# A scan between expert steps: closing each row in pieces inside the next row's steps

**Trace summary.** The page is one execution under the profiler, slowest core; times in us unless marked ns, Lnnn a source line. Parts: engine busy times, 40 slices in busy tenths (PEclk is TensorE's granted clock), DMA queues, the critical chain, the costliest instruction groups (busy, mean ns, idle before and its releaser), DMA issues. The chain is left out here.

```text
span 3503.3 us, 63003 instructions
## 1 busy us (share of the span) xinstructions
PE 3100.9 (89%) x18320; PEld 2593.7 (74%) x18321; DVE 2332.4 (67%) x3017; ACT 1124.5 (32%) x1933; POOL 599.5 (17%) x678
## 2 busy tenths in 40 slices
PE   5698989896699989989979999998999899899469
PEld 3274646564598988889879889897989788798435
DVE  4514141423689688778859887986886888698535
ACT  2203030312334344334334343433343443343200
POOL 0240000000112112211211121121122111122234
PEclk8799999998799999999999999999999999999789
DMA  9212121211668777768677786876777677687789
GB/s 337 106 49 96 51 96 45 91 56 58 203 166 216 201 186 214 190 196 219 166 212 200 180 210 183 224 165 201 181 207 198 180 214 174 202 216 170 196 269 324
DMA packets 298851, 617.36 MB, mean 176 GB/s; under 512 B 25044, under 2 KB 173012, under 8 KB 260088
## 3 DMA queue, kind: packets, MB, share of 16 engines
q0 software_dynamic: 59264, 273.83, 33.1%
q1 hardware_dynamic: 226424, 317.39, 27.7%
q10 hardware_dynamic: 13056, 25.17, 1.9%
HBM read 363.49 MB, written 252.80 MB: 176 GB/s over the span
## 5 line engine op out<-in xcount | busy, mean ns | idle before, releaser
L996 PE MATMUL ph<-x_hi,w_hi 128*128 128x256 f32 x3944 | 1144.4, 290 | 136.9 <-DVE w_lo L1200 58.3
L996 PE MATMUL ph<-x_lo,w_hi 128*128 128x256 f32 x3944 | 1129.3, 286 | 0.0
L996 PE MATMUL ph<-x_hi,w_lo 128*128 128x256 f32 x3944 | 1129.1, 286 | 0.0
L996 PEld LDWEIGHTS ph<-x_hi,w_hi 128*128 128x128 f32 x3944 | 768.4, 195 | 180.2 <-issue 91.3
L996 PEld LDWEIGHTS ph<-x_lo,w_hi 128*128 128x128 f32 x3944 | 769.6, 195 | 12.1
L996 PEld LDWEIGHTS ph<-x_hi,w_lo 128*128 128x128 f32 x3944 | 769.2, 195 | 0.0
L1245 DVE TENSOR_TENSOR_SCAN h_states<-dA,h_states 128x1024 f32<-128x1024 f32 x256 | 585.1, 2286 | 8.4
L1010 PE MATMUL po<-w_hi,h_hi 128*128 128x512 f32 x980 | 390.8, 399 | 24.2 <-DVE h_lo L1226 24.2
L1010 PE MATMUL po<-w_lo,h_hi 128*128 128x512 f32 x980 | 388.1, 396 | 0.0
L1010 PE MATMUL po<-w_hi,h_lo 128*128 128x512 f32 x980 | 383.0, 391 | 0.0
L1082 ACT ACTIVATE h_hi<-hidden 128x256 fp32r<-128x256 f32 x490 | 203.0, 414 | 474.7 <-DVE hidden L1221 471.7
(11 more groups left out here) (182 smaller groups left out, 3703.7 us busy)
## 6 DMA issues: line engine op xcount, KB each, us to landing
bc<-bc_d SPq DMA_DIRECT2D x130, 1024.0 KB, 5.2
ud_d<-h_states POOLq DMA_DIRECT2D x128, 1024.0 KB, 9.5
w_raw<-in_w SPq DMA_DIRECT2D x336, 256.0 KB, 5.3
ys_d<-og POOLq DMA_DIRECT2D x72, 512.0 KB, 6.3
xin<-in_x SPq DMA_DIRECT2D x8, 1024.0 KB, 9.2
xn_d<-xno ACTq DMA_DIRECT2D x8, 1024.0 KB, 10.4
xnT_d<-xnT ACTq DMA_DIRECT2D x8, 1024.0 KB, 8.5
xn_b<-xnT_d SPq DMA_DIRECT2D x4, 2048.0 KB, 9.2
```

What stands on the lines that cost most here:

```text
L996: last = eng.matmul(ph[RING4[f]][:, n * SLOTS:(n + 1) * SLOTS], w[f][:, at:at + P], x[:, c, :], start=(n == 0 and c == 0 and p == 0), stop ...
```

**Timings so far.**

| | before |
|---|---|
| median of 3 runs | 3502.57 us (3495.71 to 3507.61) |
| profiled execution, its time | 3504.76 us |
| profiled execution, its span | 3503.3 us |
| TensorE matmuls (PE) | 3100.9 us, 89% of the span |
| VectorE (DVE) | 2332.4 us, 67% |
| ScalarE (ACT) | 1124.5 us, 32% |
| GpSimd (POOL) | 599.5 us, 17% |
| DMA | 617.36 MB, mean 176 GB/s |
| scan, L1245 | 256 operations, mean 2286 ns |
| 128x256 multiply, L1216 | 490 operations, mean 411 ns |

**Task.**

```python
x = L0_attn_x                                    # 4 x 1024 tokens x 512, float32
xn = _layernorm(x)
# state-space block: per token a scan over 16 states of 512 channels
deltaA  = exp(delta * A);  deltaBu = delta * u * Bm
h = dA * h + dBu;          y_t = sum over n of h[n] * c[n]      # scan over 1024 tokens
y = ys + u * D
attn = (y * silu(r)) @ W_out + xs
# experts: 8 experts, top 2 of each token, hidden width 1792
ffn = sum over the token's two experts of weight * ((silu(x w1) * (x w3)) @ w2)
out = x + attn + ffn
```

**Patch.** A row no longer has a closing step: the groups are of eight steps, so that there are 64 scan steps, and up to 16 plain steps behind them, of which six have expert work. Each of the eight scan steps of a row also loads an eighth of the previous row's sum and gate factor (128 x 2 x 128 each), multiplies them and stores the product. The arrays in device memory get one more row at the front, row 0, whose sum and gate factor are filled with zeros in the first stage. The last row is closed as a whole after three plain steps. There are four raw weight buffers in place of three. The requests on the SyncE queue stand in another order, and `delta` and `du` are requested there, not on GpSimd's queue, within the last scan step of a row.

```diff
-GROUP = 9
+GROUP = NST // 2
+LATE = 3
@@ first stage, gpsimd
+            for name in ("ud", "sr"):
+                eng.dma_start(d[name][0:1, :, :, :].rearrange("o p c (s n) -> (o p) (c s) n", n=DM),
+                              bcast(zero_row[:, :].unsqueeze(1), [P, 2 * SEQ // DM, DM])).then_inc(ys_filled, 16)
@@ experts_and_scan
-        raw = [sb(f"w_raw{i}", [P, CHUNK]) for i in range(3)]
+        raw = [sb(f"w_raw{f}", [P, CHUNK]) for f in range(WR)]      # WR = 4
+        y_piece = sb("y_piece", [P, 2, PIECE])                       # PIECE = SEQ // GROUP
+        sr_piece = sb("sr_now", [P, 2, PIECE])
@@ sync
-            def body(k, scan, final, plain):
-
-                weights(k, [NF - 1])
+            def body(k, scan):
+
+                weights(k + 1, (3, 0, 1, 2))
                 if scan is None:
-                    weights(k + 1, range(NF - 1))
+                    weights(k + 1, (4, 5, 6))
                     return
                 row, r, j = scan
-                at = (row * (GROUP - 1) + j) * NS + NS
-                for chunks, i in (((0, 1, 2), 0), ((3, 4), 1), ((5,), None)):
-                    if i is not None:
-                        weights(k + 1, chunks)
-                        eng.wait_ge(scan_step, at + done["q", i, 0])
-                        bc_load(row * NST + j * 2 + 2 + i, i)
-                    else:
-                        weights(k + 1, chunks)
+                at = k * NS + NS
+                eng.wait_ge(scan_step, at + done["q", 0, 0])
+                bc_load(row * NST + j * 2 + 2, 0)
+                weights(k + 1, (4,))
+                with eng.If(j > GROUP - 2):
+                    with eng.If(row < ROWS - 1):
+                        eng.wait_ge(scan_step, at + done["p", 1, 0])
+                        load(du, "du", row + 1).then_inc(row_in, 16)
+                        eng.wait_ge(dA_ready, k * 4 + 4)
+                        load(delta, "delta", row + 1).then_inc(row_in, 16)
+                weights(k + 1, (5, 6))
+                eng.wait_ge(scan_step, at + done["q", 1, 0])
+                bc_load(row * NST + j * 2 + 3, 1)
@@ gpsimd, a scan step
+                row, r, j = scan
+                with eng.If(k > 0):
                     outputs(k - 1)
+                    added(k - 1, 1)
+                eng.dma_start(y_piece[:, :, :], before_piece("ud", row, j)).then_inc(y_in, 16)
+                eng.dma_start(sr_piece[:, :, :], before_piece("sr", row, j)).then_inc(y_in, 16)
+                eng.wait_ge(xg_turned, k + 2)
+                eng.sem_inc(pool_sync, 1)
+                gather(k + 2)
+                with eng.If(k > 0):
                     stored(k - 1)
+                add_y(row, k, 0)
+                added(k, 0)
+                eng.wait_ge(y_final, k + 1)
+                eng.sem_inc(pool_sync, 1)
+                eng.dma_start(before_piece("yg", row, j), y_piece[:, :, :]).then_inc(y_out, 16)
+                add_y(row, k, 1)
+                eng.wait_ge(y_out, k * 16 + 16)
+                eng.sem_inc(pool_sync, 1)
@@ vector, after the chunk f == NF - 2 of a scan step
+            def gate_piece(k):
+
+                eng.wait_ge(y_in, k * 32 + 32)
+                flat = lambda v: v[:, :, :].rearrange("p c n -> p (c n)")
+                eng.scalar_tensor_tensor(out=flat(y_piece), in0=flat(y_piece), scalar=0.5, in1=flat(sr_piece),
+                                         op0=ALU.mult, op1=ALU.mult).then_inc(y_final, 1)
```

More of the change, by code:

```diff
@@ L51 @@
 ROWS = BATCH * PAIRS
-GROUP = 9
+GROUP = NST // 2
 PLAIN = 2 * NT - ROWS * GROUP
 NK = ROWS * GROUP + PLAIN
-assert PLAIN > 0 and 2 * (GROUP - 1) == NST
+LATE = 3
+assert PLAIN > LATE and ROWS * GROUP * SLOTS <= 2 * TOKENS * TOP
 EPS = 1e-5
@@ L200, in _ @@
                               bcast(zero_row[:, :].unsqueeze(1), [P, SH, DM])).then_inc(ys_filled, 16)
-            eng.wait_ge(ys_filled, (NT - TOKENS * TOP // SLOTS) * 16)
+            for name in ("ud", "sr"):
+                eng.dma_start(d[name][0:1, :, :, :].rearrange("o p c (s n) -> (o p) (c s) n", n=DM),
+                              bcast(zero_row[:, :].unsqueeze(1), [P, 2 * SEQ // DM, DM])).then_inc(ys_filled, 16)
+            eng.wait_ge(ys_filled, (NT - TOKENS * TOP // SLOTS + 2) * 16)
         @block.scalar
@@ L330, in row @@
         def row(name, b, c, h):
-            return d[name][ds(b * PAIRS + c // 2, 1), :, c % 2, h * HALF:(h + 1) * HALF].rearrange("o p n -> (o p) n")
+            return d[name][ds(b * PAIRS + c // 2 + 1, 1), :, c % 2, h * HALF:(h + 1) * HALF].rearrange("o p n -> (o p) n")
         @block.tensor
@@ L712, in experts_and_scan @@
     HR = 4
+    WR = 4
     RING3 = [0, 1, 2, 0, 1, 2, 1]
+    PIECE = SEQ // GROUP
     RING4 = [f % HR for f in range(NF)]
@@ L765, in experts_and_scan @@
         y_in = sem("y_in")
-        sr_in = sem("sr_in")
         y_added = sem("y_added")
@@ L769, in experts_and_scan @@
         og_free = sem("og_free")
-        yg_free = sem("yg_free")
         bc_in = [sem(f"bc_in{i}") for i in range(2)]
@@ L788, in meta, with all_steps @@
             return eng.value_load(t.meta[0:1, what, ds(k + 1, 1)], min_val=0, max_val=most)
-        def all_steps(eng, body, between=None):
+        def all_steps(eng, body, rows_done=None, last_row=None):
             with eng.Fori(0, BATCH) as b:
@@ L794, in all_steps @@
                     row = b * PAIRS + r
[L795 to L803, removed]
+                    with eng.Fori(0, GROUP) as j:
+                        body(row * GROUP + j, (row, r, j))
+            if rows_done:
+                rows_done()
+            for first, count in ((0, LATE), (LATE, PLAIN - LATE)):
+                with eng.Fori(0, count) as j:
+                    live = meta(eng, 2, ROWS * GROUP + first + j, 1)
+                    with eng.If(live > 0):
+                        body(ROWS * GROUP + first + j, None)
+                if first == 0 and last_row:
+                    last_row()
         @block.sync
@@ L807, in chunk @@
             def chunk(e, h, f):
-                dst = raw[RING3[f]]
+                dst = raw[f % WR]
                 at = h * HM + f * P
@@ L818, in weights, with free @@
                 again = meta(eng, 1, k, 2)
[L819 to L826, removed]
+                with eng.If(again > 0):
+                    e = meta(eng, 0, k, E - 1)
+                    h = meta(eng, 3, k, 1)
+                    for f in chunks:
+                        eng.wait_ge(w_ready, free(k, f))
                         chunk(e, h, f)
-                    with eng.Else():
-                        eng.wait_ge(w_ready, free)
+                with eng.Else():
+                    for f in chunks:
+                        eng.wait_ge(w_ready, free(k, f))
                         eng.sem_inc(raw_in[f], 48)
+            def free(k, f):
+                prev = k * NF + f - WR if f >= WR else (k - 1) * NF + WR + f if WR + f < NF else (k - 1) * NF + f
+                return prev + 1 + 1
             def bc_load(m, i):
@@ L835, in bc_load, with load @@
                               bcast(d["bc"][ds(m, 1), :, :].rearrange("o s n -> o (s n)"), [P, 2 * SEQ])).then_inc(bc_in[i], 16)
-            def body(k, scan, final, plain):
-                weights(k, [NF - 1])
+            def load(buf, name, row):
+                return eng.dma_start(buf[:, :, :], d[name][ds(row + 1, 1), :, :, :].rearrange("o p c n -> (o p) c n"))
+            def body(k, scan):
+                weights(k + 1, (3, 0, 1, 2))
                 if scan is None:
-                    weights(k + 1, range(NF - 1))
+                    weights(k + 1, (4, 5, 6))
                     return
                 row, r, j = scan
-                at = (row * (GROUP - 1) + j) * NS + NS
-                for chunks, i in (((0, 1, 2), 0), ((3, 4), 1), ((5,), None)):
-                    if i is not None:
-                        weights(k + 1, chunks)
-                        eng.wait_ge(scan_step, at + done["q", i, 0])
-                        bc_load(row * NST + j * 2 + 2 + i, i)
-                    else:
-                        weights(k + 1, chunks)
+                at = k * NS + NS
[11 more added lines that the diff above has]
+                bc_load(row * NST + j * 2 + 3, 1)
             e0 = meta(eng, 0, 0, E - 1)
-            for f in range(NF - 1):
-                if f >= 3:
-                    eng.wait_ge(w_ready, before(f, RING3) - NF + 1 + 1)
+            for f in range(NF):
+                if f >= WR:
+                    eng.wait_ge(w_ready, f - WR + 1 + 1)
                 chunk(e0, 0, f)
                 if f == 2:
+                    load(delta, "delta", 0).then_inc(row_in, 16)
+                    load(du, "du", 0).then_inc(row_in, 16)
                     for i in range(2):
@@ L896, in load, with before_piece @@
             def load(buf, name, row):
-                return eng.dma_start(buf[:, :, :], d[name][ds(row, 1), :, :, :].rearrange("o p c n -> (o p) c n"))
```

(115 more changed lines are left out.)

**Estimate beforehand.** The prediction took TensorE to bound the stage at 31.24 us per step. From 3502 us, less 95 (closings), plus 28 (row changes), less 40 (stage end), plus 5 (zero fills), it forecast 3400 us, range 3340 to 3465.

**After the run.** The edit saved 4.0% of the run time.

The changed kernel takes 3365.53 us, the median of four runs (3357.61 to 3374.26), against 3505.09 us before (four runs, 3495.71 to 3512.48). The ratio is 0.9604 with a 95% interval of 0.9566 to 0.9642: 139.6 us less.

A forecast was written before the change was run, and what follows sets the result against it.

The forecast's parts named there:

- The end of the stage: Stage end: last scan step and last closing now lie under expert steps; about 40 us of 54 idle go.
- The closing steps, 95 us: Row-closing steps: mean excess of 13.6 us over 31.24 us; seven with expert work give back about 95 us.
- The cause of those stalls: Closing step: four 1 MB loads crowd the weights in the DMA engines, with three raw buffers; one VectorE wait was 21.23 us.
- Two megabytes late at a row change, 28 us against: Row changes: delta and du (2 MB) requested only in a row's last step; 4 us waiting at each of seven, 28 us.
- The pieces fit: Scan steps: small piece loads and a 0.4 us multiply per step fit beside TensorE's 31 us.
- The feared chain on GpSimd: Rival: GpSimd's longer queue delays 64 steps by 2.5 us, 160 us back, about 3560 us; slower overall had 0.07.
- TensorE's 31.24 us step: Steps with all engines in stride: TensorE bounds them at 31.24 us, and no other engine adds up to that.
- the zero fills: First stage: filling with zeros may cost 5 us.

**Why the prediction was right, and where its sum was not.**

The forecast was 3400 us, in a range of 3340 to 3465; 3365.5 us was measured. The main cause of the gain is that work which stood without expert matmuls beside it, or stalled them, now lies under TensorE's steps. With the closing in pieces and the new end of the stage alone, the kernel took 3419.8 us against 3507.5 us: 87.8 of some 140 us. That kernel still had the three buffers with the old order of requests, and a check that the kernel before makes in every step: TensorE reads a value that says whether the step has expert work, and branches on it. Leaving out the check in the scan steps gave 33.0 us more (3386.7 us), and four raw buffers with the new order of requests the last 21.2 us (3365.5 us).

**The end of the stage: right.** The forecast gave 40 us. In the traces TensorE stood still for 62.4 us between its last expert matmul and the output stage before, and for 19.0 us after: 43.4 us. Putting the product and the store of the last row behind all expert steps again cost 5.2 us only, not clear of noise; the rest of the stillness had been the last scan step's two sums and the load behind them.

**The closing steps, 95 us: over-sized.** The prediction took the excess of two closing steps over 31.24 us as the mean of all seven (its two steps give 13.8 us, not 13.6, which moves the sum by less than 2 us). Both met a change of weights. The trace shows that only five of the seven closings stalled, all at such a change; the other two took 31.0 and 31.2 us. And part of the excess is the change's own: the two steps around one still take about 7 us too much in the changed kernel. The ten steps around the five stalled closings took 396.4 us before, 357.0 us with the closing in pieces alone, and 344.3 us with the four buffers, the new order and no check as well. So the pieces brought 39 us there, which fits the 87.8 us less the 43.4 at the end.

**The cause of those stalls: right, but half of it.** The prediction took it that the closing step's four loads of 1 MB crowd the weights, with three raw buffers to cover it. Four transfers of 1 MB were posted within 2 us (three of the loads it named and an add into the sum; the fourth load came 10 us later), and weights that land in 5.3 us took 19.8. But this stalls only where the weights have too little reserve. Four buffers and the new order, with closing steps kept, gave 50.4 us and left two of the five stalls; beside the closing in pieces, with the check still there, they gave 30.8 us. The two remedies share about 20 us, so their single gains must not be added. Whether the fourth buffer or the order does the work was not tried, nor was the move of delta's and du's requests to SyncE's queue, which counts here with the pieces.

**Two megabytes late at a row change, 28 us against: wrong.** Delta and du, the next row's inputs, were requested late, but ScalarE waited only once for delta, 2.3 us in the whole trace. Delta's loads landed in 7.3 us (median) on SyncE's queue, and six of the seven first steps of a new row took 30.7 us; the seventh has a change of weights.

**The pieces fit: right.** A scan step with pieces takes 30.7 us, as long as the last steps without scan. The feared chain on GpSimd did grow: its idle time before the copy of a step's ids fell from about 10.9 us to 4.9 us in ordinary steps, and it still kept pace with TensorE.

**What the prediction did not see: the check.** It held TensorE's 31.24 us step to be its floor; it was 30.7. In 45 steps TensorE had waited at the step boundary, 24.5 us in all, on the read of a value and the branch on it, which a loop with work in every step no longer needs. Putting the check back into the changed kernel cost 23.4 us, with the waits back; between the two kernels with three buffers it made 33.0 us of difference (29 us by their ratios to the kernel before). The check's removal stands in TensorE's part of the change, which the diff above leaves out, and the prediction did not weigh it: it read the rows of a step's length, and not the small waits of the engine that bounds it.

So the sum missed by 34.5 us with larger errors inside: the closings brought some 50 us less than forecast, the row changes cost some 26 us less, 3.8 us were lost ahead of the first step where 5 had been put down for the zero fills, and two gains had no term of their own: the check (33.0 us, measured with three buffers), and what the buffers with the new order bring beside the pieces (21.2 us), since the prediction had counted them as a help at the closings only. These errors went against each other, and that the time came out inside the range is in part luck.

**What to carry to other kernels.**

When an excess of a rare step is multiplied by its number, check several of them first, and subtract what a neighbour with the same other events costs. Look at the bounding engine's own small waits for which the profile shows no releaser ("issue"): about 0.5 us at the boundary of 45 steps was worth as much as a fourth buffer with a new order of requests. Where two remedies treat one stall (spread the transfers, or hold more in reserve), run each alone before adding them.

**What the runs showed of the hardware.**

A read of one integer with a branch, put back into TensorE's scan steps, left gaps of 0.65 us on average (22.2 us in 34 steps). The same check stands in that kernel's steps without scan, which showed no gap and took 30.7 us. The DMA engines' share was 0.91 in a window of the former (1600 to 1660 us) and 0.23 in one of the latter (3090 to 3150 us), so the read may be slow under traffic; that was not tried, and the scan steps also lie in a deeper loop. The Trainium skill gives about 108 ns for a compare-and-branch (Advanced Engine Details and Errata, Control Flow Timing); the measured gap is six times that, and the branch alone would not explain it.

The instruction queue carried 95 packets before and 24 after (before, then after: packets, MB, share):

```profile
q14 instruction: 95, 0.78, 0.1%
```

```profile
q14 instruction: 24, 0.20, 0.0%
```

From 1795 to 1850 us, around one closing step, it carried 8 before, and none in the ordinary steps from 1572 to 1636 us. With the closing steps kept and four buffers it carried 93. So entering and leaving the closing step, a second body in the loop, loads code. The Trainium skill says so of a branch to code outside the fetched window (Runtime: NRT & Kernel Launch, Instruction fetch mechanics); the trace agrees on the loads, and what they cost by themselves was not measured.
